# Another order of the first loads, and a weight softmax moved behind the first embedding step

## The diff under test

SyncE's load of the query, key and value weights moves from ahead of the small embedding tables to behind them. The load of `cst`, the routing constants, moves from the small tables' group to the end of the second layer's weights and counts on that group's semaphore. On VectorE the softmax of the value weights and the copy of the identity to bfloat16 move from ahead of the table preparation to behind the first pipeline step. VectorE waits for the second layer's group once more, ahead of the routing.

```diff
         load(ids[:], dr["idsT"], "ids_in")
-        load(wqT, rows(dr["L0_attn_wqT"], KD), "w0_in")
-        load(wkT, rows(dr["L0_attn_wkT"], KD), "w0_in")
-        load(w_vs, rows(dr["L0_attn_wvT"], KD), "w0_in")
         load(typ_i[:], dr["typesT"], "small_in")
...
         load(ident[:], dr["ident"], "small_in")
-        load(cst[:], dr["cst"], "small_in")
+        load(wqT, rows(dr["L0_attn_wqT"], KD), "w0_in")
+        load(wkT, rows(dr["L0_attn_wkT"], KD), "w0_in")
+        load(w_vs, rows(dr["L0_attn_wvT"], KD), "w0_in")
         load(w_qkv[:, :, 0:D], rows(dr["L0_ffn_Wq"], KD), "wf_in")
...
         load(w_router[:], rows(dr["routerT"], KD), "w1_in")
+        load(cst[:], dr["cst"], "w1_in")
...
-        pe.wait_ge(s["small_in"], 16 * 8)
+        pe.wait_ge(s["small_in"], 16 * 7)
         pe.wait_ge(s["wa"], 2)
         pe.wait_ge(s["wv_s"], 2)
...
-        dve.wait_ge(s["w0_in"], 48)
-        for k in range(KD):
-            dve.tensor_reduce(wv_small[:, k:k + 1], w_vs[:, k, :], AX.X, ALU.max, negate=True).then_inc(s["wv_mx"], 1)
-        for k in range(KD):
-            dve.wait_ge(s["wv_ex"], k + 1)
-            dve.reciprocal(wv_small[:, 4 + k:5 + k], wv_small[:, 2 + k:3 + k]).then_inc(s["wv_ri"], 1)
-            dve.wait_ge(s["wv_ri"], k + 1)
-            dve.tensor_scalar(w_vs[:, k, :], w_vs[:, k, :], wv_small[:, 4 + k:5 + k], 1.0 / D, ALU.mult, ALU.mult
-                              ).then_inc(s["wv_s"], 1)
-        dve.wait_ge(s["small_in"], 16 * 8)
-        dve.tensor_copy(ident_b[:], ident[:]).then_inc(s["ident_b"], 1)
+        dve.wait_ge(s["small_in"], 16 * 7)
         dve.tensor_copy(typ, typ_i[:]).then_inc(s["prep"], 1)
...
-        for i in range(-6, B + 2):
+        step_ab(-6)
+        dve.wait_ge(s["w0_in"], 48)
+        for k in range(KD):
+            dve.tensor_reduce(wv_small[:, k:k + 1], w_vs[:, k, :], AX.X, ALU.max, negate=True).then_inc(s["wv_mx"], 1)
+        for k in range(KD):
+            dve.wait_ge(s["wv_ex"], k + 1)
+            dve.reciprocal(wv_small[:, 4 + k:5 + k], wv_small[:, 2 + k:3 + k]).then_inc(s["wv_ri"], 1)
+            dve.wait_ge(s["wv_ri"], k + 1)
+            dve.tensor_scalar(w_vs[:, k, :], w_vs[:, k, :], wv_small[:, 4 + k:5 + k], 1.0 / D, ALU.mult, ALU.mult
+                              ).then_inc(s["wv_s"], 1)
+        dve.tensor_copy(ident_b[:], ident[:]).then_inc(s["ident_b"], 1)
+        for i in range(-5, B + 2):
             step_ab(i)
...
         dve.wait_ge(s["e_lgs"], B)
+        dve.wait_ge(s["w1_in"], 16 * 8)
```

More of the change, by code:

```diff
@@ L845, in _ @@
         pe.wait_ge(s["ident_b"], 1)
-        pe.wait_ge(s["w1_in"], 16 * 7)
+        pe.wait_ge(s["w1_in"], 16 * 8)
         xn_T(0)
```

## The program it belongs to

```python
def _L0_tok_ref(input_ids, token_type_ids, word_emb, pos_emb, type_emb, gamma, beta):
    x = word_emb[input_ids]
    x = x + pos_emb[jnp.arange(S)][None, :, :]
    x = x + type_emb[token_type_ids]
    mean = jnp.mean(x, axis=-1, keepdims=True)
    var = jnp.mean(jnp.square(x - mean), axis=-1, keepdims=True)
    x = (x - mean) * jax.lax.rsqrt(var + EPS)
    return x * gamma + beta

def _L0_attn_ref(x, wk, wq, wv):
    wv_stoch = (jax.nn.softmax(wv, axis=0) * (1.0 / d)).T
    query = x @ wq
    key_t = jnp.swapaxes(x @ wk, -1, -2)
    value = x @ wv_stoch
    scores = jnp.einsum('bnd,bdm->bnm', query, key_t) * scale
    attn = jax.nn.softmax(scores, axis=1) - jnp.eye(N, dtype=x.dtype)
    return attn @ value
...
h = _L0_tok_ref(x, mask_BS_i1_0, ...)
h = h + _L0_attn_ref(_layernorm(h), ...)
h = h + _L0_ffn_ref(_layernorm(h), ...)    # 16 heads, then 8 dense experts
h = h + _L1_attn_ref(_layernorm(h), ...)   # 16 heads, rotary, causal
h = h + _L1_ffn_ref(_layernorm(h), ...)    # argmax routing to one of 8 experts
```

## Baseline

| what | value |
|---|---|
| median of 3 runs | 855.71 us (855.31 to 856.59) |
| the profiled execution, its own time | 854.76 us |
| its span in the trace | 853.0 us |
| TensorE busy with matmuls | 735.5 us, 86% |
| VectorE, GpSimd, ScalarE busy | 50%, 37%, 28% |
| TensorE's granted clock, mean | 0.949 |
| the same in the first five fortieths of the span, in tenths | 9 9 8 7 8 |
| VectorE's copy of the identity to bfloat16 (L1158) | 0.23 us at 13.39 |
| end of VectorE's table preparation (L1161) | 14.37 us |
| first transposes of a layer-one tile on TensorE (L585) | 21.57 us |
| last expert table of layer one: issued, first use after it that waits for all of that group (L1274) | 19.2 us, 32.70 us |

### Its profile

One profiled execution on the slowest core, in us unless ns is written; L12 is line 12 of the kernel. 1 busy time (PEld: TensorE's weight loads), 2 busy tenths in 40 slices (PEclk: granted clock), 3 DMA queues, 4 the chain that ended last, 5 costly groups with the idle time before them and its releaser, 6 DMA issues.

```text
span 853.0 us, 16451 instructions
## 1 busy us (share of the span) xinstructions
PE 735.5 (86%) x5914; PEld 482.3 (57%) x5915; DVE 423.2 (50%) x933; ACT 239.1 (28%) x527; POOL 315.3 (37%) x563
## 2 busy tenths in 40 slices
PE   1856899998999999986899999998529999999993
PEld 1544565555655655543576667665416666666662
DVE  3755577667776565523566575655342222222221
ACT  1223434433344433331233333333201111111110
POOL 4863455555554332324222222120022343434331
PEclk9987899999999999998999999999659999999997
DMA  7400000000000000005900000000280111111110
GB/s 216 125 14 7 8 7 8 9 1 2 2 3 2 1 2 2 1 2 201 308 27 14 27 26 26 15 26 26 77 271 26 39 44 43 41 45 45 39 33 12
DMA packets 27507, 38.87 MB, mean 46 GB/s; under 512 B 5101, under 2 KB 20654, under 8 KB 27440
## 3 DMA queue, kind: packets, MB, share of 16 engines
q1 hardware_dynamic: 23360, 27.73, 10.0%
q0 software_dynamic: 4080, 10.23, 4.2%
HBM read 31.52 MB, written 7.21 MB: 45 GB/s over the span
## 4 chain that ended last, share of the span: by engine, by line
PE 73%; DVE 7%; DMA 5%; SPq 4%; issue 4%; ACT 3%; POOL 2%; DVEq 0%; POOLq 0%; ACTq 0%
PE PS L591 28%; PE PS L876 14%; PE PS L891 8%; PE PS L763 4%; PE PS L604 4%; PE PS L585 3%; DMA W<-W 3%; SPq L373 3%; PE PS L769 2%; PE PS L630 2%; PE PS L710 2%; PE PS L779 2%; PE PS L909 2%; SPq L325 2%; ACT W L930 2%
## 5 line engine op out<-in xcount | busy, mean ns | idle before, releaser
L591 PE MATMUL PS<-W 128*128 128x256 f32 (+3 forms) x968 | 309.2, 461 | 20.0 <-ACT W L930 7.5
L591 PEld LDWEIGHTS PS<-W 128*128 128x128 f32 x968 | 162.3, 198 | 108.9 <-issue 74.3
L930 ACT ACTIVATE W<-PS 128x256 f32<-128x256 f32 (+2 forms) x210 | 82.3, 408 | 241.2 <-PE PS L585 120.3
L876 PE MATMUL PS<-W,late 128*128 x368 | 121.7, 475 | 1.8 <-DVE late L1482 1.8
L876 PEld LDWEIGHTS PS<-W,late 128*128 128x128 f32 x368 | 67.9, 194 | 40.2 <-issue 11.9
L585 PE MATMUL PS<-ident,W 128*128 128x128 f32 x288 | 50.0, 288 | 22.1 <-DVE W L1144 19.3
L415 POOL TENSOR_SCALAR rs<-mv 128x1 f32<-128x1 f32 x80 | 19.7, 246 | 120.0 <-DVE mv L1136 119.2
L430 POOL TENSOR_TENSOR rs<-rs,neghalf 128x1 f32<-128x1 f32 x96 | 57.0, 594 | 8.0
L585 PEld LDWEIGHTS PS<-ident,W 128*128 128x128 f32 x288 | 33.9, 143 | 43.0 <-issue 27.6
L544 POOL DMA_INDIRECT out<-v_all,si x23 | 23.2, 1009 | 90.0 <-DVE v_all L1458 86.1
L520 POOL TENSOR_TENSOR pad<-W 128x256 f32<-128x256 f32 x32 | 22.5, 725 | 81.2 <-DVE W L1369 81.2
(11 more groups left out here) (168 smaller groups left out, 1044.4 us busy)
## 6 DMA issues: line engine op xcount, KB each, us to landing
W<-in_gateT SPq DMA_DIRECT2D x8, 704.0 KB, 9.7
W<-in_upT SPq DMA_DIRECT2D x8, 704.0 KB, 11.0
W<-in_downT SPq DMA_DIRECT2D x8, 640.0 KB, 10.4
W<-in_L_ffn_We SPq DMA_DIRECT2D x8, 256.0 KB, 6.3
xn_rows<-W SPq DMA_DIRECT2D x16, 128.0 KB, 1.7
h_rows<-h SPq DMA_DIRECT2D x16, 128.0 KB, 1.8
W<-W SPq DMA_DIRECT2D x64, 2.0 KB
W<-in_downT SPq DMA_DIRECT2D x8, 64.0 KB, 11.0
```

Source lines behind the costliest of these rows:

```text
L591: ins = pe.matmul(dst, a, b, start=n == 0, stop=n == len(lhsT) - 1)
L876: ins = pe.matmul(PS[:, 1 + 2 * half + n, 0:IH], xsT[u][:, k, :], w, start=k == 0, stop=k == KD - 1)
L930: act.activation(dst, src, ACT.Copy, **k).then_inc(s[sem], 1)
```

## Forecast, written ahead of the run

TensorE was taken to bound most of the kernel but not its start, where waits run over the constants' load, VectorE and GpSimd. The first normalization 3.3 us earlier gave 855.7 - 3.3 = 852.4 us, range 850.6 to 854.6.

## Timing with the edit

Change in run time: -0.35%.

The changed kernel takes 852.59 us (median of 12 runs, 849.94 to 855.12), the kernel before, timed beside it, 855.84 us (12 runs, 853.43 to 857.36). The ratio is 0.9965, with a 95% interval of 0.9948 to 0.9981: faster by 3.25 us in the medians, by 1.6 to 4.5 us with the interval. A ratio here is estimated from the single runs, so it can differ a little from the quotient of the two medians. The profiled execution took 852.34 us, with a span of 850.6 us against 853.0.

The account below looks back on a forecast made before the run.

Parts of the forecast that it names:

- The path and the sign: Kernel start: waits run over the constants' load, VectorE and GpSimd to TensorE's first transposes; faster by over 0.2% with 0.79.
- The group of small tables opens at 8.9 us, VectorE's first step ends at 11.9: Kernel start: identity issued at about 4.1 us lands 4.8 later; preparation needs 0.8 us, the first step's statistics previously ended 16.52.
- The weights are there at 11.1 and cost no wait: Ahead of the softmax on VectorE: weight loads, issued until about 5.6 us, land at 11.1 us without any wait.
- The softmax of the value weights and the copy of the identity put 2.35 us on the chain and hide 1.1: Before the first normalization: softmax 2.1 us plus copy 0.25, hiding VectorE's 1.1 us wait for GpSimd; normalization at about 14.3.
- TensorE's product of the weights ends near 15 us, ahead of the first transposes at about 18: TensorE at the start: the weight product ends near 15 us, before the first transposes at about 18 us.
- What VectorE gains at the start shifts the rest: Whole kernel: TensorE's first transposes wait for VectorE, so the first normalization's 3.3 us gain carries through to the total time.
- The way to a slower kernel, by the clock: Early slices: denser start makes two 21 us slices run at 0.8 instead of 0.9, losing some 5 us; slower with 0.04.
- The feed-forward loads keep their slack, and the constants are needed far later: Layer one's last expert table keeps several microseconds' slack, constants needed hundreds later; late feed-forward loads could cost the whole gain.

## Afterwards

### Why the prediction was right

The path and the sign were right: the gain comes from the start of VectorE's work. That the number came out so close is in part luck, as two sizes missed in opposite directions. Before, VectorE stood until 13.39 us for a group of small table loads whose last member, the routing constants, landed 7.3 us after its issue; now the group's last load, the identity, is issued at 4.08 us, ahead of 768 KB of attention weights, and lands at 8.78. The first normalization starts 3.41 us sooner. When one wait was added that held the changed kernel's preparation until 12.72 us, with the loads in the new order and all else alike, the gain was gone (ratio 1.0013, 0.9992 to 1.0033; late in the second layer 0.50 us over before instead of 2.72 under). It takes two parts together. With the loads in the new order but the softmax of the value weights in front, VectorE waited for the weights at 12.72 us and the first normalization came 1.36 us later than before. With the softmax moved and the weights' loads in front of the tables, the first normalization started at 17.70, where it was before (17.64). The move of the constants adds little to these two: with the constants put back as the last table, ahead of the weights, the group opened 0.28 us later and the kernel still took 0.9980 of the time before (0.9965 to 0.9995); with only the constants moved the first normalization came 0.85 us sooner and the time didn't move clear of noise (0.9995, 0.9983 to 1.0007).

Point by point:

- *The group of small tables opens at 8.9 us, VectorE's first step ends at 11.9.* Measured 8.78 and 11.78.
- *The weights are there at 11.1 and cost no wait.* This missed. They landed at 11.97, the last of them after 6.4 us, and VectorE waited 0.21 us. The prediction let 5.5 us pass from the last issue to the landing, what the 64 KB identity had taken, for a load of 256 KB. That the miss cost so little is luck: in three other traces with the weights at this place in the queue they landed at 12.7 to 12.9. The changed kernel took 2.24 us from the release by the weights to the first normalization, so with such a landing it would start at 15.0 to 15.1 us, an estimate, 2.6 to 2.7 us sooner than before instead of 3.4.
- *The softmax of the value weights and the copy of the identity put 2.35 us on the chain and hide 1.1.* The start of the first normalization came out as predicted, 14.23 against 14.3 us. The price was mis-sized: with the softmax left out, the normalization started 1.22 us sooner but ended only 0.75 us sooner. It then runs beside GpSimd's addition for the next tile and takes 0.95 us, while behind the softmax, with that addition done, it takes 0.48. The net price is 0.75 us, not 1.25. The page "SBUF — State Buffer" of the Trainium skill, section "SBUF: two separate sides", says that a VectorE operation with two inputs in SBUF and a GpSimd operation that reads SBUF take turns on a shared pair of ports. The traces agree, 0.95 us beside the addition and 0.48 without it.
- *TensorE's product of the weights ends near 15 us, ahead of the first transposes at about 18.* This held: it ended at 15.79, the transposes started at 17.69.
- *What VectorE gains at the start shifts the rest.* This was too simple, and it is the step that missed. The 3.41 us became 4.31 in the fill of the pipeline: the first normalization also took 0.48 us instead of 0.95, and sixteen products of TensorE took 4.12 us instead of 4.64, so that GpSimd no longer waited 0.40 us behind them. Then the gain fell to 2.78 within three steps, and stands at 2.72 late in the second layer, as TensorE's granted clock came out lower in the new trace: twelve products in 5.92 us instead of 4.96 (clock 0.55 and 0.66), the next twelve in 5.06 instead of 4.52, sixteen in 5.02 instead of 4.75. The gain in front was undersized by 0.9 us and about 1.5 us of clock were left out of the sum, so the 3.3 us predicted and the 3.25 in the medians agree more closely than the steps do. The interval of the measurement, 1.6 to 4.5 us, holds either.
- *The way to a slower kernel, by the clock.* It was priced at 5 us; the clock cost about 1.5, net, in the one trace looked at. Whether the denser start lowers the clock or the executions differ by chance stays open. The twelve products that took 5.92 us instead of 4.96 took 6.08 with the constants put back among the tables, where the start was about as early, but 4.96 with the softmax left out, where it was earlier still, and 5.47 with the tables held back, where it was not early. The page "TensorE: Matmul & The Clock Gate" of the Trainium skill, section "What's actually happening", calls it "run-variable" how many of a kernel's first products run at the low clock. That the traces here differ, one execution each, is in keeping with that and doesn't prove it.
- *The feed-forward loads keep their slack, and the constants are needed far later.* Both held: VectorE's wait for the feed-forward loads in the fourth step shows no idle time after, and the constants landed at 28.1 us.

### What to carry to other kernels

A semaphore that counts a group of loads opens with the worst of them, so a table that the first step doesn't need belongs in another group, and what the first step needs goes out ahead of the large loads. Reordering the loads pays only if the engine's program order follows: an instruction that needs the late load must stand behind the work that the early load releases. For parts worth half a per cent, compare the start of one late instruction in the traces as well as the times, and choose it ahead of stages where TensorE's clock changes from run to run.

### What the runs showed that was not expected

- With the last load of a group taken away, the load before it landed later than it had. The identity took 5.5 us to land with the constants' load behind it, and 6.9 and 6.6 us, at the same place in the queue, in the two kernels in which a 256 KB load of the feed-forward weights followed it instead. Three traces show this; the cause was not tested.
- The constants' load took 7.3 us behind the weights and 4.5 us ahead of them, at the same size of 88 KB.
- The same load at the same place in the queue scatters: the value weights, issued at 5.54 us in four traces, landed once at 11.97 and three times at 12.7 to 12.9.
- Two traces lose 3.2 us in a single step of the second layer (14.59 and 14.58 instead of 11.40 us), where the granted clock is 0.72 and not 1.00; in both the same four products took 2.05 us instead of 1.11.
